# Attention kernel: a four-column reciprocal with a widening copy, and an earlier copy of the lower sums

### What is the reference?

```python
def gat_layer(x, graph, W, b):
    h = x @ W
    s = jnp.einsum('bnd,bmd->bnm', h, h) * graph
    s = jnp.where(s == 0.0, NEG_INF, s)
    a = jax.nn.softmax(s, axis=2)
    return jnp.einsum('bnm,bmd->bnd', a, h) + b
heads = jax.vmap(lambda W, b: gat_layer(flow_x, graph, W, b))(Wh, bh)   # 8 heads
...
x = jax.nn.leaky_relu(cat, negative_slope=0.01)
out = gat_layer(x, graph, W_out, b_out)
# around it: x = _layernorm(x + _L0_gnn_ref(...)); x = _layernorm(x + _L1_gnn_ref(...))
# x: (8, 1024, 64), graph: (1024, 1024)
```

### Which lines change?

VectorE now takes the reciprocal of four columns of `sums` alone (`inverse`), and a new function `widen` copies these to the 64-fold columns of `rinv`, for both halves of a unit after the second reciprocal. The exponential still waits for the semaphore of the reciprocal, the transpose on TensorE for that of the copies. On ScalarE `take_sum(v - 1, 0)` stands ahead of `exp(v, 1)` instead of behind it. One setup semaphore is merged with another.

```diff
@@ ScalarE, unit
                     if t < BY_DMA:
                         hi(v, t)
+                    if t == 0 and not first:
+                        take_sum(v - 1, 0)
                     if t == 3 and not last:
                         take_y(v + 1, 1)
...
                     elif not last:
                         exp(v + 1, 0)
-                    if t == 0 and not first:
-                        take_sum(v - 1, 0)
                     if t >= BY_DMA:
                         copy(v, t)
@@ TensorE, repeat_inverse
-                pe.wait_ge(s("rinv"), 2 * v + 4)
+                pe.wait_ge(s("wide"), 2 * v + 2)
@@ VectorE
             def invert(v, cc):
                 dve.wait_ge(s("probs"), 8 * v + 4 * cc + 6)
                 dve.wait_ge(s("rinv_rows"), v + 1)
+                nc.vector.reciprocal(inverse[:, 4 * cc:4 * cc + 4], sums[:, 4 * cc:4 * cc + 4]).then_inc(s("rinv"), 1)
+
+            def widen(v, cc):
+                dve.wait_ge(s("rinv"), 2 * v + cc + 3)
                 where = rinv[:].rearrange("p (c i g f) -> p c g i f", c=2, g=2, f=F)[:, cc]
-                total = sums[:, 4 * cc:4 * cc + 4].rearrange("p (g i) -> p g i", g=2)
-                nc.vector.reciprocal(where, total.unsqueeze(3).to_broadcast([P, 2, 2, F])).then_inc(s("rinv"), 1)
+                narrow = inverse[:, 4 * cc:4 * cc + 4].rearrange("p (g i) -> p g i", g=2).unsqueeze(3).to_broadcast([P, 2, 2, F])
+                nc.vector.tensor_copy(where, narrow).then_inc(s("wide"), 1)
@@ VectorE, unit
                     if t == 2 and not first:
                         invert(v - 1, 1)
+                        widen(v - 1, 0)
+                        widen(v - 1, 1)
```

More of the change, by code:

```diff
@@ L173, in residual_graph_layers @@
         rinv = sb("rinv", [P, HALF])
+        inverse = sb("inverse", [P, T])
         cur_scale = sb("cur_scale", [P, 1])
@@ L728, in _ @@
             pe.wait_ge(s("pair_tanh"), 8)
-            pe.wait_ge(s("neg_ident"), 1)
+            pe.wait_ge(s("av_all_made"), 2)
             def slots(tag, start, end):
@@ L1213, in _ @@
             dve.wait_ge(s("se_made"), 1)
-            v.tensor_scalar(av_all[:], ident[:], -1.0, None, ALU.mult).then_inc(s("neg_ident"), 1)
+            v.tensor_scalar(av_all[:], ident[:], -1.0, None, ALU.mult).then_inc(s("av_all_made"), 1)
             def slots(tag, start, end):
@@ L1521, in _ @@
             fold_sum(v)
+            widen(v, 0)
+            widen(v, 1)
             add_output(0)
```

### What did one profiled run look like?

The page is one execution under the profiler, slowest core; times in us unless marked ns, Lnnn a source line. Parts: engine busy times, 40 slices in busy tenths (PEclk is TensorE's granted clock), DMA queues, the critical chain, the costliest instruction groups (busy, mean ns, idle before and its releaser), DMA issues. The chain is left out here.

```text
span 2179.0 us, 40087 instructions
## 1 busy us (share of the span) xinstructions
PE 1855.4 (85%) x10446; PEld 986.2 (45%) x10446; DVE 1768.8 (81%) x2831; ACT 1486.8 (68%) x2262; POOL 1372.3 (63%) x820
## 2 busy tenths in 40 slices
PE   7887666289999999999999999999999999888884
PEld 4443222145445454544545455454544545444442
DVE  4459995788878887887888788788878878887877
ACT  3214444387877886787787678778777877877783
POOL 0118996267766765776676577567667757765662
PEclk9989998599999999999999999999999999999997
DMA  8000000064544454454445445444544544544453
GB/s 214 18 1 0 0 0 2 10 115 78 101 92 78 86 107 77 77 102 91 77 92 101 77 80 105 84 77 92 100 77 82 110 78 78 103 90 78 78 85 70
DMA packets 635431, 166.97 MB, mean 77 GB/s; under 512 B 631921, under 2 KB 633201, under 8 KB 635377
## 3 DMA queue, kind: packets, MB, share of 16 engines
q1 hardware_dynamic: 629824, 165.10, 39.9%
q10 hardware_dynamic: 5552, 1.20, 0.4%
HBM read 13.13 MB, written 2.10 MB: 7 GB/s over the span
## 5 line engine op out<-in xcount | busy, mean ns | idle before, releaser
L1368 DVE CUSTOM_DVE_ANT_0 masked<-ps,adj_mask,cur_scale 128x1024 f32<-128x1024 f32 x576 | 725.6, 1260 | 120.4 <-PE ps L826 113.3
L1619 POOL TENSOR_TENSOR d_lo<-probs,d_hi 128x1024 f16<-128x1024 f32 x288 | 614.9, 2135 | 87.6 <-ACT d_hi L462 71.6
L1611 POOL TENSOR_SCALAR zm<-zc 128x512 f32<-128x512 f32 x142 | 272.5, 1919 | 441.3 <-ACT zc L490 378.4
L453 ACT ACTIVATE probs<-masked,shift 128x1024 f32<-128x1024 f32 x288 | 327.8, 1138 | 153.3 <-DVE rinv L1387 150.8
L453 ACT ACTIVATE probs<-masked,neg_max 128x1024 f32<-128x1024 f32 x288 | 328.8, 1142 | 65.3 <-DVE rinv L1387 64.8
L861 PE MATMUL ps<-pt,xs 128*64 128x256 f32 x2304 | 279.4, 384 | 95.3 <-DVE osum L1395 95.3
L826 PE MATMUL ps<-ax,y_hi 128*128 (+1 forms) x1152 | 347.6, 384 | 1.6 <-ACT ax L544 1.4
L826 PE MATMUL ps<-ax,y_lo 128*128 (+1 forms) x1152 | 344.9, 381 | 0.0
L839 PE MATMUL ps<-ident,probs 128*128 128x128 f32 x2304 | 304.3, 275 | 24.1 <-DVE ax L1421 14.9
L462 ACT ACTIVATE d_hi<-probs 128x1024 f16<-128x1024 f32 x288 | 303.5, 1054 | 15.2
L839 PEld LDWEIGHTS ps<-ident,probs 128*128 128x128 f32 x2304 | 265.0, 142 | 104.3 <-issue 53.9
(11 more groups left out here) (257 smaller groups left out, 2373.4 us busy)
## 6 DMA issues: line engine op xcount, KB each, us to landing
pt_hi<-d_hi SPq DMA_TRANSPOSE x288, 3.3
pt_lo<-d_lo SPq DMA_TRANSPOSE x288, 3.3
adjT<-in_adjT SPq DMA_DIRECT2D x8, 512.0 KB, 7.2
tmp_d<-in_adj SPq DMA_DIRECT2D x8, 512.0 KB, 3.8
x_nat<-in_x SPq DMA_DIRECT2D x8, 256.0 KB, 7.9
out<-x SPq DMA_DIRECT2D x4, 512.0 KB, 4.5
mask_t<-in_HT SPq DMA_DIRECT2D x2, 256.0 KB, 4.4
w_all<-in_WhT ACTq DMA_DIRECT2D x2, 256.0 KB, 6.4
```

What stands on the lines that cost most here:

```text
L453: act.activation(probs[:, t % 4, :], masked[:, t % 2, :], ACT.Exp, scale=-1.0, bias=(shift if t < BY_DMA else neg_max)[:, t % 2:t % 2 + 1] ...
L1368: nc.vector.tensor_tensor_reduce(out=masked[:, t % 2, :], in0=ps[:, 2 * (t % 2):2 * (t % 2) + 2, :].rearrange("p a b -> p (a b)"), in1=adj ...
L1611: g.tensor_scalar(zm[:], zc[:, cc, :], 0.0, -0.99, ALU.min, ALU.mult).then_inc(s("zm"), 1)
L1619: g.tensor_tensor(d_lo[:, t, :], probs[:, t, :], d_hi[:, t, :], ALU.subtract).then_inc(s("d_lo"), 1)
```

### How fast was the old version?

| | us |
|---|---|
| median of 3 runs (2182.41 to 2184.97) | 2182.66 |
| the profiled execution, its own time | 2181.25 |
| its span | 2179.0 |
| PE (TensorE matmul) busy | 1855.4 (85%) |
| DVE (VectorE) busy | 1768.8 (81%) |
| ACT (ScalarE) busy | 1486.8 (68%) |
| POOL (GpSimd) busy | 1372.3 (63%) |

### Did it help?

The edit saved 2.2% of the run time.

The changed kernel takes 2136.16 us (median, 2134.2 to 2136.58) against 2182.66 us: a ratio of 0.9783, 95% interval 0.9766 to 0.98. That is 46.5 us off, where 62 were forecast.

A forecast was written before the change was run, and what follows sets the result against it. No engine was full; TensorE came nearest, held by waits for VectorE and ScalarE. Net 0.95 us in some 59 units and half or less in 13 made about 62 us off 2182.66: 2120 us, range 2070 to 2158.

The forecast's parts named there:

- its wait for the folded sums is the one that the change shortens: TensorE before half 1 of a unit: with the copy first, the fold begins about 1.0 us sooner, 1.49 us falling to 0.4.
- A net 0.95 us for each of 59 ordinary units: Attention units: 0.95 us off each of some 59, the main part of the about 62 us forecast.
- a few tenths: TensorE in an ordinary unit: a few tenths of a us of the shortened folded-sums wait move on to its next wait.
- tile 4's exponential: ScalarE: may start about 1.6 us earlier against the reciprocal's start, so the wait for it shrinks.
- strongest way to the other side: ScalarE's in-order list: waiting copy delays tile 1's exponential 0.9 us, unit 0.25 us longer, 2200 us; slower by over 0.2%: 0.05.
- The other 13 units give half of that or less: Attention units that are not ordinary: each gains half of 0.95 us or less.
- VectorE loses about 170 us of work: VectorE: 251.3 us of wide reciprocals go, some 80 us of small reciprocals and copies come; only shortened TensorE waits count.
- 0.4 us for a widening copy: VectorE: each of 144 copies of 128x256, from half the 689 ns of a 128x512 copy plus some overhead.
- The small reciprocal: VectorE: each of 144 reciprocals of four columns, estimated at 0.15 us, in place of a wide one of 1745 ns.

### Why was the prediction right in its mechanism and too large in its sum?

**The main cause of the outcome, 2182.66 to 2136.16 us, is the earlier copy of the lower sums on ScalarE.** Moved alone, with the wide reciprocals left as they were, it took the kernel to 2141.58 us, a ratio of 0.98 against 0.9783 for the whole change, with intervals that overlap. It takes TensorE's wait for the folded sums in a steady unit from 1.50 to 0.55 us. The narrow reciprocal with copies, made alone, took 2219.7 us, 1.6% more than before. What the earlier copy is worth hangs on what stands beside it: it took 42.9 us off with the wide reciprocals (2184.51 to 2141.58) and 83.5 us beside the narrow reciprocal with widening copies (2219.7 to 2136.16), but it cost 22.0 us beside the narrow reciprocal with a widening that doesn't wait (2105.78 to 2127.74).

- *TensorE is the engine that counts, and its wait for the folded sums is the one that the change shortens.* Right: 1.49 us was to fall to 0.4, and fell from 1.50 to 0.55 in a steady unit.
- *A net 0.95 us for each of 59 ordinary units.* This is the term that was mis-sized. A steady unit (one of the head units that repeat each other) fell by 0.54 us, and the 55 intervals between head units by 0.60 on average, 32.9 us in all, where 0.95 each would have made 52. The forecast let "a few tenths" move to the next wait and counted on getting them back at tile 4's exponential. There was nothing to get back: in a steady unit before, TensorE waits for other engines in two places alone, for the folded sums and for `y_lo`. What moved is 0.46 us: TensorE's wait for `y_lo` grew from 0.28 to 0.74 us, since tile 1's exponential starts 0.89 us later against TensorE's work (from 0.17 us ahead of the product's end to 0.72 behind it), the mask of tile 3 waits for it, and `y_lo` stands behind that mask in VectorE's list. The forecast had told this mechanism as its strongest way to the other side; it came true in part and ate half of the 0.95 us. With the copy put back behind the exponential and a widening that doesn't wait, the wait for `y_lo` was 0.26 us, a unit 21.62 instead of 21.99 us, and the kernel took 2105.78 us.
- *The other 13 units give half of that or less, about 6 us.* Wrong in the other direction: the 16 other intervals between units gave 15.2 us, 12.2 of them in the 7 that make the second layer's input. About 5 us of these 12.2 come from TensorE's clock, told below. No step of the forecast holds that, so this much of its nearness is luck.
- *VectorE loses about 170 us of work, 0.4 us for a widening copy.* The direction was right, the size not: 127.6 us went (251.3 less 24.4 and 99.3). The small reciprocal was as estimated (0.170 us for 0.15). The copy took 0.277 us at its shortest but 0.729 in the mean, since it is held until a subtraction of GpSimd ends. In the head units of the change this cost TensorE nothing: with a widening that never took over 0.42 us they were as long to a hundredth of a per cent (1222.45 against 1222.48 us). In the output units it cost 0.74 us each.
- *One saving for both parts, and nothing for how VectorE's copies meet GpSimd.* The forecast priced the two edits together, at one wait, and named no wait of the copies. Each part alone shortens that wait: the move to 0.55 us, the narrow reciprocal, by letting ScalarE begin tile 0's exponential early, to 0.62. Together it is 0.55 again. What the narrow reciprocal could have given was lost either to the order that delays tile 1's exponential or, without that order, to the copies' waits. With neither of the two the same narrow reciprocal gave 3.6%, 2183.99 to 2105.78 us, without the copy's move.

That the copies wait for GpSimd was shown by three things. In a steady unit of the kernel that took 2219.7 us the pair takes 3.16 us, the first copy 1.015 and the second 2.228, and its end (1306.94) stands 0.15 us behind that of GpSimd's third subtraction (1306.79). In the traces of this kernel and of the changed one every copy of over 0.45 us, 133 and 65 of the 144, ends 0.15 us behind the end of an instruction of GpSimd. And replacing the operation alone brought the widening to 0.386 to 0.420 us and the kernel from 2219.7 to 2105.78 us. What in the chip holds the copy is not to be seen in a trace. The Trainium skill, page "SBUF — State Buffer", section "Who interferes with whom", says that VectorE and GpSimd share a pair of memory ports, that a copy of VectorE within SBUF may take this pair and then one of the two engines waits for the other's whole instruction, and that a `tensor_reduce` never does so on this chip. The three rows of durations agree with it: 277 to 1735 and 262 to 2230 ns for the copy, 386 to 420 ns for the reduction.

The order of ScalarE also decided how much the copies waited, which the forecast did not foresee: that the change escaped the worst of it was luck. In a steady unit of the changed kernel GpSimd pauses for 0.14 us in front of its last subtraction, since ScalarE is late with that one's input, and the second copy begins in the pause:

```profile
1313.68 0.28 DVE L1392 COPY rinv<-inverse 128x256 f32<-128x256 f32 x1
...
1313.74 2.22 POOL L1628 TENSOR_TENSOR d_lo<-probs,d_hi 128x1024 f16<-128x1024 f32 x1
```

With the old order, in the kernel that took 2219.7 us, GpSimd's subtractions follow each other without a pause, and the last one has begun when the second copy comes:

```profile
1304.59 2.20 POOL L1628 TENSOR_TENSOR d_lo<-probs,d_hi 128x1024 f16<-128x1024 f32 x1
...
1304.72 2.23 DVE L1392 COPY rinv<-inverse 128x256 f32<-128x256 f32 x1
```

In the changed kernel the second copy took 0.277 to 0.282 us in all 72 units.

### What carries over to other kernels?

When two edits of a change shorten the same wait, a sum over both counts it twice; run each alone, since here one gave nearly the whole gain and the other, alone, made the kernel slower. Then run them again when a third thing has changed: the edit that gave the gain cost 22 us once the widening no longer waited. A piece of work that is moved ahead in an engine's list may stall that list until its input is there: read what stands behind it, and price the next two waits of the engine that counts, not only the one that goes away. Price a replacement operation from a row where it runs beside the same neighbours; the operation that is quickest by itself (0.28 us) was on average slower here than a plain one of 0.40 us.

### What did the runs show of the hardware that was not expected?

The wide reciprocal took 1741 to 1750 ns and the four-column one 166 to 176 ns in all the kernels that have them; only the copy varied, by a factor of eight (0.262 to 2.23 us).

TensorE's clock made some 5 us of the difference between the two profiled executions. In the 7 intervals that make the second layer's input, the mean granted clock before was 0.94 in four and 1.00 in three; after, 0.94 in one. The windows of such an interval with the lower mean, before (us, then busy time of PE, PEld, DVE, ACT and POOL, and behind them granted clock, DMA share and GB/s):

```profile
651.00:654.00 3.00, 0.87 (x7) 0.44 (x5) 2.13 (x3) 2.50 (x5) 0.78 (x1) 1.00 0.00 0
654.00:657.00 3.00, 3.00 (x13) 2.14 (x12) 2.05 (x4) 1.72 (x3) 0.00 (x0) 0.51 0.00 0
```

The same place after:

```profile
651.00:654.00 3.00, 1.25 (x11) 1.26 (x12) 2.81 (x5) 1.71 (x3) 0.00 (x0) 1.00 0.00 0
654.00:657.00 3.00, 3.00 (x19) 1.64 (x18) 2.94 (x5) 2.32 (x4) 0.00 (x0) 1.00 0.00 0
```

Before, TensorE ran at 0.51 in the second of these windows, near the lower of its two levels (1.2 of 2.4 GHz); after, it stayed at 1.00. Ahead of that it had paused for equally long in both; the 0.87 and 1.25 us of work in the first windows differ only by where their edges cut the pause. The work that ended it, before and after:

```profile
653.57 1.32 PE L839 MATMUL ps<-ident,probs 128*128 128x128 f32 x7 [2.13 <-ACT probs L453]
```
```profile
652.75 0.98 PE L840 MATMUL ps<-ident,probs 128*128 128x128 f32 x7 [2.13 <-ACT probs L454]
```

Such a pause of about 2.1 us (1.76 in the last of the seven) stands in each of these intervals, in all six kernels seen here, and 12 of the 42 were followed by a fall, 1 to 4 in a kernel. Why these and not the others, and so whether the change has a part in it, stays open. An interval took 30.66 us with the fall and 28.98 without it, 1.68 us apart, so three falls less are 5.0 us that no row of waits would have foretold. One fall that the execution before did not have, among the last 9 intervals (30.25 us, at a mean clock of 0.94), takes a part of it back.
